# A linear recurrence on one Trainium2 core: a tree of levels replaced by runs of 8 steps and spans of 8 runs

**Profiler page.** The page is one execution under the profiler, slowest core; times in us unless marked ns, Lnnn a source line. Parts: engine busy times, 40 slices in busy tenths (PEclk is TensorE's granted clock), DMA queues, the critical chain, the costliest instruction groups (busy, mean ns, idle before and its releaser), DMA issues. The chain is left out here.

```text
span 1290.7 us, 23507 instructions
## 1 busy us (share of the span) xinstructions
PE 1062.6 (82%) x6680; PEld 585.1 (45%) x6680; DVE 891.7 (69%) x2533; ACT 619.4 (48%) x1301; POOL 451.6 (35%) x556
## 2 busy tenths in 40 slices
PE   4766589999999999999868984999457599489991
PEld 3444234444444444444255652666333466356660
DVE  4899588888888888888065672777463666457772
ACT  5654126666666666666726521554240265135540
POOL 1155211122222222111202773666510057636664
PEclk9677569999999999999987996999875699889996
DMA  2013323222343233220000131333400011223326
GB/s 79 13 62 101 88 51 73 41 61 62 63 87 60 49 69 66 61 61 18 11 3 15 54 84 51 88 88 87 148 20 0 1 36 53 78 69 87 90 78 207
DMA packets 85222, 81.05 MB, mean 63 GB/s; under 512 B 15093, under 2 KB 70694, under 8 KB 85066
## 3 DMA queue, kind: packets, MB, share of 16 engines
q1 hardware_dynamic: 75626, 60.00, 19.4%
q0 software_dynamic: 9216, 19.02, 4.6%
q10 hardware_dynamic: 256, 0.53, 0.2%
HBM read 51.65 MB, written 30.59 MB: 64 GB/s over the span
## 5 line engine op out<-in xcount | busy, mean ns | idle before, releaser
L896 DVE TENSOR_REDUCE b_mx<-b_ps_sm 128x1 f32<-128x512 f32 (+3 forms) x768 | 379.7, 550 | 64.2 <-PE b_ps_sm L812 36.3
L775 ACT ACTIVATE b_probs<-b_ps_sm 128x1024 f32<-128x1024 f32 (+3 forms) x384 | 290.8, 808 | 196.6 <-PE b_ps_sm L850 195.9
L828 PE MATMUL b_ps_o<-b_probs,v 128*9 128x512 f32 (+3 forms) x1536 | 161.4, 493 | 0.5 <-POOL b_probs L756 0.3
L756 POOL TENSOR_SCALAR_AFFINE_SELECT b_probs<-b_probs 128x512 f32<-128x512 f32 x128 | 81.5, 636 | 202.4 <-ACT b_probs L775 202.4
L808 PE MATMUL b_ps_sm<-b_k_stack,b_q_stack 72*128 72x512 bf16 (+1 forms) x480 | 143.9, 340 | 1.2
L812 PE MATMUL b_ps_sm<-b_maskneg,b_ident_b 128*128 128x128 bf16 x512 | 114.7, 229 | 0.0
L850 PE MATMUL b_ps_sm<-b_q_stack,b_k_stack 75*128 75x512 bf16 (+1 forms) x480 | 110.6, 327 | 0.0
L1141 POOL DMA_INDIRECT slots<-f2rows,f2slot x64 | 63.3, 989 | 120.4 <-ACT f2rows L1225 101.2
L1432 POOL DMA_INDIRECT parted<-f1e_y,f1e_xs x80 | 76.6, 958 | 63.7 <-DVE f1e_y L1529 62.8
L1432 POOL DMA_INDIRECT parted<-f2e_y,f2e_xs x80 | 76.7, 958 | 63.5 <-DVE f2e_y L1529 62.6
L808 PE MATMUL b_ps_sm<-k_stack,q_stack 72*128 72x512 bf16 (+3 forms) x288 | 89.7, 361 | 10.8 <-POOL b_maskneg L730 9.8
(11 more groups left out here) (310 smaller groups left out, 2014.9 us busy)
## 6 DMA issues: line engine op xcount, KB each, us to landing
b_k_stack<-k_parts SPq DMA_DIRECT2D x30, 192.0 KB
b_q_stack<-q_parts SPq DMA_DIRECT2D x90, 64.0 KB
f1e_xs<-slots SPq DMA_DIRECT2D x80, 65.0 KB, 1.9
f2e_xs<-slots SPq DMA_DIRECT2D x80, 65.0 KB, 1.8
f1e_back<-parted SPq DMA_DIRECT2D x4, 1024.0 KB, 9.1
f2e_back<-parted SPq DMA_DIRECT2D x4, 1024.0 KB, 9.1
k_stack<-k_parts SPq DMA_DIRECT2D x18, 192.0 KB
q_stack<-q_parts SPq DMA_DIRECT2D x54, 64.0 KB
```

Of the source, the lines that this page charges most:

```text
L756: nc.gpsimd.affine_select(out=blk, in_=blk, compare_op=ALU.is_ge, fill=0.0, base=0, pattern=[[0, G], [1, P]], channel_multiplier=-1).then_ ...
L775: nc.scalar.activation(probs[:, i % 3, 2 * hp:2 * hp + 2, 0:w], ps_s[:, hp, :, 0:w], ACT.Exp, scale=SCALE).then_inc(s["exp"], 1)
L828: mm = nc.tensor.matmul(ps_o[32 * j:32 * j + HD + 1, lo - hf * HALFQ:HALFQ], keep.v[:, b * NT + kb, g * G + j, :], probs[:, i % 3, j, 0:w] ...
L896: nc.vector.tensor_reduce(mx[:, u % 2, c // HALFQ, j * NT + qt:j * NT + qt + 1], ps_sm[:, bank_of[at], 0:keys], AX_X, ALU.max).then_inc(s[ ...
```

**Old kernel.**

| what | value |
|---|---|
| time, median of 3 runs | 1293.64 us |
| the profiled execution's own span | 1290.7 us |
| PE busy / PEld busy | 1062.6 us (82%) / 585.1 us (45%) |
| DVE busy | 891.7 us (69%) |
| ACT busy / POOL busy | 619.4 us (48%) / 451.6 us (35%) |
| `project_out` with its statistics | about 651 to 677 us of the span |
| `state_space` with its statistics | about 950 to 1019 us of the span |

**Task.**

```python
A, Bw, C = (spectral_normalize(W) for W in (W_A, W_B, W_C))   # 10 power iterations each
xb = einsum('bti,hi->bth', layernorm(x), Bw)                   # the drive
def step(h, xb_t):
    h = h @ A.T + xb_t
    return (h, h)
_, hs = lax.scan(step, zeros((4, 128)), swapaxes(xb, 0, 1))    # 1024 steps
x = x + einsum('bth,oh->bto', swapaxes(hs, 0, 1), C)
```

**Modification.** The 1024 steps of a batch are cut in runs of 8 steps, and the 128 runs in 16 spans of 8 runs. With powers of A the new code first finds the end of each run from the normalised input (8 accumulated products with `driveT`, which holds B, AB, ..., A^7 B), then the end of each span, the state ahead of each span and the state ahead of each run. From there each run goes through its 8 steps in order, all 128 runs of a batch at once: one product with B and one with A, accumulated in PSUM and copied to `s_hs` by ScalarE (batches 0 and 2) or VectorE (batches 1 and 3). Batches 0 and 1 go first, then 2 and 3, between whose steps the outputs of the first two are computed. `xnT` is stored by step within the run. `project_out` makes 28 powers of A (A to A^8, by eights to A^64, by 64s to A^896) and the 7 products with B instead of 10 powers. All of them stand in a buffer that the stages ahead use for `xnT` and two of the three `probs` buffers.

```diff
--- before.py
+++ after.py
@@ -77,7 +77,7 @@
 
     x = keep.x
     xn = sb("a_xn", [P, TILES, D])
-    xnT = sb("a_xnT", [P, TILES, P])
+    xnT = keep.powers[:, 0:TILES, :]
     stats = sb("a_stats", [P, TILES, 6])
     mv = sb("a_mv", [P, TILES, 2])
     std = sb("a_std", [P, TILES])
@@ -430,6 +430,7 @@
             link(v.reciprocal(sigma[:, :], sigma[:, :]))
             v.tensor_scalar(keep.a_nat[:, :], w_ssm[:, 0, :], sigma[:, 0:1], None, ALU.mult)
             v.tensor_scalar(keep.a_T[:, :], w_ssmT[:, 0, :], sigma[:, 0:1], None, ALU.mult)
+            v.tensor_scalar(keep.b_nat[:, :], w_ssm[:, 1, :], sigma[:, 1:2], None, ALU.mult)
             v.tensor_scalar(keep.b_T[:, :], w_ssmT[:, 1, :], sigma[:, 1:2], None, ALU.mult)
             v.tensor_scalar(keep.c_T[:, :], w_ssmT[:, 2, :], sigma[:, 2:3], None, ALU.mult).then_inc(s["scaled"], 1)
 
@@ -651,7 +652,9 @@
     ones_row = sb("b_ones_row", [PARTS, T], BF16)
     ident_b = sb("b_ident_b", [P, P], BF16)
     maskneg = sb("b_maskneg", [P, P], BF16)
-    probs = sb("b_probs", [P, 3, G, HALFQ])
+    n = G * HALFQ // P
+    probs = [keep.powers[:, r * n:(r + 1) * n, :].rearrange("p k c -> p (k c)").rearrange("p (j c) -> p j c", j=G) for r in range(2)]
+    probs.append(sb("b_probs", [P, G, HALFQ]))
     mx = sb("b_mx", [P, 2, 2, G * NT])
     top = sb("b_top", [P, 2, G * NT])
...
@@ -910,6 +913,9 @@
 
 LEVELS = T.bit_length() - 1
 GROUP = 4
+RUN = 8
+RUNS = T // RUN
+SPANS = RUNS // RUN
 
 
 class Stats:
@@ -943,6 +949,17 @@
                                  op0=ALU.mult, op1=ALU.mult)
 
 
+def power_set(level):
+
+    k = 1 << level
+    if k < RUN:
+        return 0, k, k
+    if k < RUN * RUN:
+        return RUN - 1, k // RUN, k // RUN
+    k //= RUN * RUN
+    return 2 * (RUN - 1), k, min(k, SPANS - 2 - k)
+
+
 def project_out(nc, ctx, dram, keep):
 
     def sb(name, shape, dt=F32):
@@ -953,6 +970,7 @@
     a_pow = sb("c_a_pow", [P, 2, P])
     ps_t = ctx.enter_context(nc.psum_tensor("c_ps_t", [P, 2, GROUP * P], F32))
     ps_y = ctx.enter_context(nc.psum_tensor("c_ps_y", [P, 2, GROUP * P], F32))
+    ps_more = ctx.enter_context(nc.psum_tensor("c_ps_more", [P, 2, 512], F32))
     ps_a = ctx.enter_context(nc.psum_tensor("c_ps_a", [P, 512], F32))
     s = semaphores(nc, ctx, "out", "w_o turned copied projected added squared power")
     groups = TILES // GROUP
@@ -965,14 +983,23 @@
 
     @block.tensor
     def _(pe):
-        def square(level):
-            pe.wait_ge(s["power"], level)
+        def raise_power(level):
+
+            pe.wait_ge(s["power"], level + 1)
             natural = a_pow[:, level % 2, :]
-            nc.tensor.matmul(ps_a[:, 0:P], natural, keep.a_powT[:, level - 1, :], start=True, stop=True)
-            nc.tensor.matmul(ps_a[:, P:2 * P], keep.a_powT[:, level - 1, :], natural, start=True, stop=True).then_inc(s["squared"], 1)
+            first, have, more = power_set(level)
+            for lo in range(0, more, 4):
+                n = min(4, more - lo)
+                nc.tensor.matmul(ps_more[:, lo // 4, 0:n * P], natural, keep.a_powT[:, first + lo:first + lo + n, :], start=True, stop=True)
+            nc.tensor.matmul(ps_a[:, 0:P], keep.a_powT[:, first + have - 1, :], natural, start=True, stop=True).then_inc(s["squared"], 1)
+
+        def drive_powers():
+            pe.wait_ge(s["power"], LEVELS + 1)
+            nc.tensor.matmul(ps_more[:, 0, :], keep.b_nat[:, :], keep.a_powT[:, 0:4, :], start=True, stop=True)
+            nc.tensor.matmul(ps_more[:, 1, 0:3 * P], keep.b_nat[:, :], keep.a_powT[:, 4:RUN - 1, :], start=True, stop=True).then_inc(s["squared"], 1)
 
         pe.wait_ge(s["w_o"], 16)
-        level = 1
+        level = 0
         for g in range(groups + 1):
             if g < groups:
                 if g >= 2:
@@ -988,11 +1015,12 @@
                     mm = nc.tensor.matmul(ps_y[:, (g - 1) % 2, t * P:(t + 1) * P],
                                           attnT[:, (g - 1) % 2, t * P:(t + 1) * P], w_o[:, :], start=True, stop=True)
                 mm.then_inc(s["projected"], 1)
-            square(level)
+            raise_power(level)
             level += 1
         while level < LEVELS:
-            square(level)
+            raise_power(level)
             level += 1
+        drive_powers()
 
     @block.scalar
     def _(act):
@@ -1006,14 +1034,24 @@
 
     @block.vector
     def _(dve):
-        nc.vector.tensor_copy(a_pow[:, 1, :], keep.a_nat[:, :])
+        nc.vector.tensor_copy(a_pow[:, 0, :], keep.a_nat[:, :])
+        nc.vector.tensor_copy(keep.driveT[:, 0, :], keep.b_T[:, :])
         nc.vector.tensor_copy(keep.a_powT[:, 0, :], keep.a_T[:, :]).then_inc(s["power"], 1)
-        level = 1
+        level = 0
 
         def take_power(level):
-            dve.wait_ge(s["squared"], level)
-            nc.vector.tensor_copy(keep.a_powT[:, level, :], ps_a[:, 0:P])
-            nc.vector.tensor_copy(a_pow[:, (level + 1) % 2, :], ps_a[:, P:2 * P]).then_inc(s["power"], 1)
+            dve.wait_ge(s["squared"], level + 1)
+            first, have, more = power_set(level)
+            for lo in range(0, more, 4):
+                n = min(4, more - lo)
+                nc.vector.tensor_copy(keep.a_powT[:, first + have + lo:first + have + lo + n, :],
+                                      ps_more[:, lo // 4, 0:n * P].rearrange("p (k o) -> p k o", o=P))
+            nc.vector.tensor_copy(a_pow[:, (level + 1) % 2, :], ps_a[:, 0:P]).then_inc(s["power"], 1)
+
+        def take_drive():
+            dve.wait_ge(s["squared"], LEVELS + 1)
+            nc.vector.tensor_copy(keep.driveT[:, 1:5, :], ps_more[:, 0, :].rearrange("p (k o) -> p k o", o=P))
+            nc.vector.tensor_copy(keep.driveT[:, 5:RUN, :], ps_more[:, 1, 0:3 * P].rearrange("p (k o) -> p k o", o=P)).then_inc(s["power"], 1)
 
         for g in range(groups + 1):
             if g:
@@ -1029,6 +1067,8 @@
         while level < LEVELS:
             take_power(level)
             level += 1
+        take_drive()
+        dve.wait_ge(s["power"], LEVELS + 2)
         for b in range(B):
             stats.vector_rstd(nc.vector, b)
 
@@ -1562,116 +1602,182 @@
         return ctx.enter_context(nc.sbuf_tensor(name, shape, dt))
 
     xn = sb("s_xn", [P, TILES, D])
...
+    xnT = sb("s_xnT", [P, B, RUN, RUNS])
     hs = sb("s_hs", [P, B, T])
...
+    runs = sb("s_runs", [P, B, RUNS])
+    spans = sb("s_spans", [P, B, SPANS])
+    before_span = sb("s_before_span", [P, B, SPANS])
+    before_run = sb("s_before_run", [P, B, RUNS])
+    ps = ctx.enter_context(nc.psum_tensor("s_ps", [P, 8, 512], F32))
+    ps_spans, ps_before_span, ps_before_run = ps[:, 4, 0:B * SPANS], ps[:, 5, 0:B * SPANS], ps[:, 0, :]
     norm = Norm(nc, ctx, keep, "s_", xn, xnT, [HT + 1] * B)
     stats = Stats(nc, ctx, keep, "s_")
...
+    s = semaphores(nc, ctx, "scan", "ran ran_sb spanned span_sb joined before_span filled before_run "
+                   "state0 state1 state2 state3 hs0 hs1 hs2 hs3 zeroed projected added")
+    state = [s[f"state{b}"] for b in range(B)]
+    moved = [s[f"hs{b}"] for b in range(B)]
+    by_run = hs[:, :, :].rearrange("p b (c j) -> p b c j", j=RUN)
+    halves = [(0, 1), (2, 3)]
     block = ctx.enter_context(nc.Block())
 
...
+    def step_out(b, j):
+        return ps[:, 4 + 2 * (b % 2) + j % 2, 0:RUNS]
+
+    def outputs_after(half, j):
+
+        if half == 1:
+            return [j // 2] if j % 2 else []
+        return []
 
     @block.tensor
     def _(pe):
...
+        def turn(h):
+            norm.wait_xn(pe, h // 2)
+            if h >= 2:
+                pe.wait_ge(norm.s["xnT"], h - 1)
+            for t in range(GROUP):
+                mm = nc.tensor.transpose(ps[:, h % 2, t * P:(t + 1) * P], xn[:, h * GROUP + t, :], keep.ident[:, :])
+            mm.then_inc(norm.s["turned"], 1)
+
+        def run_ends(b):
+            pe.wait_ge(norm.s["xnT"], 2 * b + 2)
+            if b >= 2:
+                pe.wait_ge(s["ran_sb"], b - 1)
+            for i in range(RUN):
+                mm = nc.tensor.matmul(ps[:, 2 + b % 2, 0:RUNS], keep.driveT[:, RUN - 1 - i, :], xnT[:, b, i, :],
+                                      start=(i == 0), stop=(i == RUN - 1))
+            mm.then_inc(s["ran"], 1)
+
+        def output(g):
             if g >= 4:
                 pe.wait_ge(s["added"], g - 3)
             for t in range(GROUP):
...
+                at = (g * GROUP + t) % NT * P
+                mm = nc.tensor.matmul(ps[:, g % 4, t * P:(t + 1) * P], hs[:, g * GROUP // NT, at:at + P], keep.c_T[:, :], start=True, stop=True)
             mm.then_inc(s["projected"], 1)
+
+        for b in range(B):
+            turn(2 * b)
+            turn(2 * b + 1)
+            if b:
+                run_ends(b - 1)
+        run_ends(B - 1)
+        pe.wait_ge(s["ran_sb"], B)
+        of_span = runs[:, :, :].rearrange("p b (g j) -> p b g j", j=RUN)
+        out = ps_spans.rearrange("p (b g) -> p b g", b=B)
+        for j in range(RUN):
```

(150 more changed lines are left out.)

**Estimate beforehand.** In the recurrence TensorE and VectorE were taken to alternate, nothing hidden. A 3 us gain there against 8 us lost making the powers summed to +5 us: 1298.5 us, range 1289 to 1306.

**Outcome.** Run time went up by 0.51%.

The kernel became slower: 1300.61 us (median of 4 runs, 1299.38 to 1300.95) against 1294.31 us for the kernel before (4 runs, the three named above and one of 1294.98 us; 1292.55 to 1295.55). The ratio is 1.0051, with a 95% interval of 1.0037 to 1.0066, so 6.3 us more. The profiled execution has a span of 1299.1 us; the one of before had 1290.7 us, 8.4 us less.

The account below looks back on a forecast made before the run.

Parts of the forecast that it names:

- a loss of 8 us in the powers: In `project_out`, making the powers of A: wider level chain plus a new serial end, 8 to 9 us lost.
- a gain of 3 us in the recurrence: In the recurrence, replacing the tree: 9 us gained at the full clock, shrunk to 3 us by a falling clock.
- about 4 us in the loop of the output projection: In `project_out`, the level chain carries 12 more 128-column blocks and wider copies: about 4 us lost.
- a new serial piece behind the last statistics: End of `project_out`, before the reciprocals: copies 1.3 us, seven blocks of products, two copies 1.3 us; together 5 us lost.
- the cheaper of the two prices: End of `project_out`, seven blocks of products: 1.7 us at the full clock, against 3.4 at the low one.
- The front of the stage: Start of the recurrence, before the products that join the runs: the prediction named no loss here.
- Runs and spans: Recurrence, narrow and wider products and evictions before the steps: 11.5 us at full clock, 16 us with the clock lost.
- Steps: Recurrence, 16 dependent steps at about 1.05 us and 16 output products: 21 us, plus 1.5 us for slow first steps.
- The tail: End of the recurrence, on VectorE: it shrinks from 16.5 to 14 us.
- The strongest way to the other side: Recurrence gains 9 us, clock holding; `project_out` loses only 5 us: 1290 us. Faster by over 0.2% had chance 0.30.

**Why the prediction was right, and where its terms were not.**

**The main cause.** The change lost its time in `project_out`, where the powers of A are made, and not in the recurrence. With the new powers and the old tree the kernel is 7.7 us slower than before (ratio 1.0055, interval 1.0037 to 1.0072); with the new recurrence and the old powers (values wrong, products as many and as large) it is 1.4 us faster (ratio 0.9981, interval 0.9971 to 0.9991). The sum of these medians, 6.3 us, is what the whole change measured (1300.61 against 1294.31 us, ratio 1.0051); by the ratios it is 4.7 of 6.6 us, a gap within the intervals. The forecast was 5 us slower, 1298.5 us, by the same two terms: a loss of 8 us in the powers and a gain of 3 us in the recurrence. The direction came from the right mechanism. That the total came within 2 us owes something to luck, because the terms of the recurrence missed by up to 3 us each, to both sides.

**The powers: right in kind and size.** The forecast split the loss into about 4 us in the loop of the output projection and about 5 us in a new serial piece behind the last statistics. In the changed kernel's trace the statistics end 3.4 us later in the stage (1.8 to 2.7 us later in three other kernels with the same stage), and the serial piece takes 4.2 us (copies of the last level 1.2, seven blocks of products 1.8 with the handoff, copies 1.2, all in turn). The granted clock was still at 1.00 there, so the cheaper of the two prices named for the products held. That the end is dear because of its place was shown by moving the last products and their copies, a piece of 3.0 us, into the loop: the stage took 32.1 us, against 34.6 to 35.5 us in the four kernels with the piece at the end, and the kernel 1296.9 us, about 2 us less. Before, `project_out` ended with VectorE's statistics and their reciprocals, which the next stage needs; what stood between them added in full.

**The recurrence: the gain was 0.8 us in the trace, forecast 3.** Four terms made it up.

- *The front of the stage.* This is the largest miss: no loss was forecast, and 3.1 us were lost (16.5 us instead of 13.4 from the first normalised tile to the first product that joins the runs). About 1.2 us of it go with the clock, which came back to 1.00 only 7.6 us after the start of the stage. In two other kernels with this recurrence (the one with the old powers and the one with the last products moved into the loop) it came back about 5 us after the start, and the front took 15.2 and 15.3 us; but there the clock also fell earlier and the products behind took 15.7 us instead of 14.1, so in the sum nothing was lost by it. The other 1.9 us were not tried by any run. ScalarE's copies of the turned input now scatter it by step and are dearer (eight of 512 columns, 7.7 us busy, instead of four of 1024, 4.1 us), but eight copies of the drive at 592 ns each gave way to four of the run ends at 275 ns, so its work in the front is about as long as before. The products that join the runs also have to wait for the copy of the last run ends, where the tree began before the last copy of the drive (963.80 against 964.0 us).
- *Runs and spans.* 11.5 us at the full clock were forecast, 16 us with a clock lost under the narrow products; measured were 14.1. The clock did fall, from 1.00 in the window from 975 us to 0.92 and then 0.50 in the two behind it. What TensorE did before it fell were these narrow products, 2.51 and 2.82 us busy in the two windows of 3 us. The Trainium skill, "TensorE: Matmul & The Clock Gate", section "What's actually happening", says that the throttled state is the default and that activity releases it; the trace agrees in that the clock was back at 0.95 behind the wide products and at 1.00 all through the steps. Why it fell under products that filled most of the time is left open. With the wide products placed first, these took 2.7 us instead of 4.9, but the low clock moved onto the products behind them and into the steps, and the time stayed the same (ratio 1.0043 against 1.0051, intervals overlapping). This one other order did not escape the cost of the fall.
- *Steps.* 21 us plus 1.5 us for a low clock were forecast, 24.2 us measured, and the reason given was the wrong one: the clock was back before the steps. What failed here is the price: every product was put at 0.24 us, the price of contiguous columns. The product with A reads the state of the last step at every eighth float of `s_hs`. Its median record was 411 ns, while the same product on a contiguous tile took 275, and a step took 1.36 us instead of 1.05. With the state also kept in a contiguous tile a step took 0.89 us and the steps 17.4 us, and the kernel was about 8 us faster than the changed one, 6.7 of them in the recurrence, although the two copying engines did twice the work. The kernel before could have told: the tree's passes over every second float started 0.45 us apart, as on contiguous columns, and those over every fourth float 0.9 us apart, at the same clock. Here the Trainium skill has the matching mechanism: "SBUF — State Buffer", section "Door 1: The DMA port swizzle", says that SBUF lines hold 16 bytes, four floats, and that accesses which go to a new line each time pay. Steps of four and of eight floats do that and cost twice as much, a step of two does not and cost nothing, so the traces agree.
- *The tail.* 2.5 us of gain were forecast, 3.1 measured: four of the eight additions now stand between the steps, and the first statistics after the recurrence need not wait for its last outputs.

So the price with a lost clock was 1.9 us too high, the steps 1.7 us too low and the tail 0.6 us too low in its gain; together these give 0.8 us more gain than forecast, and the 3.1 us of the front, taken from that, are the difference between 3 and 0.8 but for rounding.

**The strongest way to the other side** was a clock that holds through the narrow products, for a gain of 9 us in the recurrence instead of 3, with the powers partly hidden: 1290 us. The clock did not hold. What could have turned the result was something else, the strided reads: with these gone the kernel took 1291.09 us, ratio 0.9984 (0.9974 to 0.9995) to the kernel before.

**What to carry to other kernels.**

A new algorithm for one stage is paid for where its constants are made: look at what ends that other stage, and put new work ahead of the chain that closes it, since the same products and copies cost 3 us at the end and at most about 1 us inside the loop. When a layout puts successive steps next to each other, every reader and writer that goes by step becomes strided; price a product by a record with the same stride (the second level of the tree was one), or keep a small contiguous copy for the critical reader. A row of narrow products can cost more than its weight loads: in all five kernels that had one the clock fell during it, and what followed paid too.

**What the runs showed of the hardware.**

- A float32 product over 128 columns that lie eight floats apart in SBUF takes a median of 411 ns per record, on contiguous columns 275 ns, both at the full clock; in the steady steps that is 0.46 against 0.22 us for a product of two passes, worked out from the step times ((1.36 - 2 x 0.22) / 2 and 0.89 / 4).
- Passes of 512 float32 columns at the full clock start 0.45 us apart when they read contiguous columns or every second one, and 0.9 us apart when they read every fourth (the tree's first two levels in the kernel before).
- The same engine can copy a PSUM bank twice at small cost: ScalarE took 0.27 us for the contiguous and 0.40 us for the strided copy of 128 columns, the second beginning 0.16 us after the first. A write of 512 columns that scatters them 128 floats apart took ScalarE a median of 1066 ns where the contiguous one had taken 592.
- The granted clock fell from 1.00 to 0.50 in a stretch in which TensorE's records filled 2.82 of 3 us (978 to 981 us), with products of 60 down to about 20 columns; it rose again behind products of 384 to 64 columns, and, with the order changed, during the 128-column products of the steps.
